# A ternary feed-forward stage: tile order, rounding engine and step-size scaling changed

## The edit

TensorE no longer runs a step as "four halves, transposes, down product" of `overlapped_twice`: slot s is written out as down product of tile s-3, gate, up and gate of tile s+1, transposes of tile s-2, last up half of tile s+1. ScalarE runs in slot s the silus of tile s, the scaling of tile s-1 and the copy of tile s-2. The rounding moves from VectorE to GpSimd for tiles 0 to 15, and stays on VectorE for the last two, behind the front of tile 17; `g` has three buffers in place of two. The scale of `w_down` goes into `dqu`, so that one operation gives the step size, which is used for the reciprocal and for the update of `H`: two small operations follow the maximum of a tile (step size, reciprocal) where there were four. All loops are unrolled. Of removed runs of lines, only the first and the last are shown.

```diff
--- before.py
+++ after.py
@@ -830,150 +830,157 @@
 
 def ternary_ffn(k, ps, xqT, dq):
     nc = k.nc
+    GB = 3
     with stage(k) as c:
         dqg = k.sb(c, "s5_gate_scale", [P, NT])
         dqu = k.sb(c, "s5_up_scale", [P, NT])
+        floor = k.sb(c, "s5_floor", [P, 1])
         sg = k.sb(c, "s5_silu", [P, 2, INNER])
-        g = k.sb(c, "s5_g", [P, 2, INNER])
+        g = k.sb(c, "s5_g", [P, GB, INNER])
         gq = k.sb(c, "s5_gq", [P, 2, INNER], BF16)
         gqT = k.sb(c, "s5_gqT", [P, 2, FM, P], BF16)
         am = k.sb(c, "s5_g_absmax", [P, 2])
-        rec = k.sb(c, "s5_g_inv_absmax", [P, 2])
...
-         done) = (k.sem("s5b_" + n) for n in names)
+        step_size, rec = k.sb(c, "s5_step_size", [P, NT]), k.sb(c, "s5_inv_step", [P, NT])
+        names = ("scales", "gate", "up", "silu", "g", "absmax", "step", "rec", "scaled", "rounded", "rounded_last", "turned",
+                 "gqT", "down", "done")
+        (scales, gate, up, silu, g_ready, absmax, step_ready, rec_ready, scaled, rounded, rounded_last, turned, gqT_ready,
+         down, done) = (k.sem("s5b_" + n) for n in names)
         block = c.enter_context(nc.Block())
         tp = [ps[:, 4 + p, :].bitcast(BF16).rearrange("p (m t) -> p m t", m=FM) for p in range(2)]
+        LAST = NT - 2
 
         @block.tensor
         def _(pe):
 
-            nc.tensor.sem_inc(silu, 2)
...
-                pe.wait_ge(gq_ready, t + 3)
+            def gate_half(t, h):
+                if t:
+                    pe.wait_ge(silu, 2 * t - 2 + h + 1)
+                for q in range(DM):
+                    last = nc.tensor.matmul(ps[:, 2 * h, :], xqT[:, q, P * t:P * t + P],
+                                            k.wq["w_gate"][:, q, 512 * h:512 * h + 512],
+                                            start=(q == 0), stop=(q == DM - 1))
+                last.then_inc(gate, 1)
+
+            def up_half(t, h):
+                if t:
+                    pe.wait_ge(g_ready, 2 * t - 2 + h + 1)
+                for q in range(DM):
+                    last = nc.tensor.matmul(ps[:, 2 * h + 1, :], xqT[:, q, P * t:P * t + P],
+                                            k.wq["w_up"][:, q, 512 * h:512 * h + 512],
+                                            start=(q == 0), stop=(q == DM - 1))
+                last.then_inc(up, 1)
+
+            def turn(t):
+                if t < LAST:
+                    pe.wait_ge(rounded, t + 1)
+                else:
+                    pe.wait_ge(rounded_last, t - LAST + 1)
+                if t >= 2:
+                    pe.wait_ge(gqT_ready, t - 1)
                 for m in range(FM):
-                    last = nc.tensor.transpose(tp[p][:, m, :], gq[:, p, m * P:m * P + P], k.identb[:])
+                    last = nc.tensor.transpose(tp[t % 2][:, m, :], gq[:, t % 2, m * P:m * P + P], k.identb[:])
                 last.then_inc(turned, 1)
+
+            def product(t):
                 pe.wait_ge(gqT_ready, t + 1)
-                pe.wait_ge(done, t + 1)
+                if t >= 2:
+                    pe.wait_ge(done, t - 1)
                 for m in range(FM):
-                    last = nc.tensor.matmul(ps[:, 6 + p, 0:D], gqT[:, p, m, :], k.wq["w_down"][:, m, :],
+                    last = nc.tensor.matmul(ps[:, 6 + t % 2, 0:D], gqT[:, t % 2, m, :], k.wq["w_down"][:, m, :],
                                             start=(m == 0), stop=(m == FM - 1))
                 last.then_inc(down, 1)
 
-            def step(new, middle, old):
...
-            overlapped_twice(pe, NT, 2, step)
+            for h in range(2):
+                gate_half(0, h)
+                up_half(0, h)
+            for s in range(NT + 3):
+                if 3 <= s <= NT:
+                    product(s - 3)
+                if s + 1 < NT:
+                    gate_half(s + 1, 0)
+                    up_half(s + 1, 0)
+                    gate_half(s + 1, 1)
+                if 0 <= s - 2 < NT:
+                    turn(s - 2)
+                if s + 1 < NT:
+                    up_half(s + 1, 1)
+                if s > NT:
+                    product(s - 3)
 
         @block.scalar
         def _(act):
-            act.wait_ge(scales, 2)
...
-            overlapped_twice(act, NT, 2, step)
+            act.wait_ge(scales, 3)
+            for s in range(NT + 2):
+                if s < NT:
+                    for h in range(2):
+                        act.wait_ge(gate, 2 * s + h + 1)
+                        if s >= 2:
+                            act.wait_ge(g_ready, 2 * s - 4 + h + 1)
+                        nc.scalar.activation(sg[:, s % 2, 512 * h:512 * h + 512], ps[:, 2 * h, :], ACT.Silu,
+                                             scale=dqg[:, s:s + 1]).then_inc(silu, 1)
+                if 0 <= s - 1 < NT:
+                    t = s - 1
+                    act.wait_ge(rec_ready, t + 1)
+                    nc.scalar.activation(g[:, t % GB, :], g[:, t % GB, :], ACT.Copy,
+                                         scale=rec[:, t:t + 1]).then_inc(scaled, 1)
+                if s >= 2:
+                    t = s - 2
+                    act.wait_ge(turned, t + 1)
+                    if t >= 2:
+                        act.wait_ge(down, t - 1)
+                    nc.scalar.activation(gqT[:, t % 2], tp[t % 2], ACT.Copy).then_inc(gqT_ready, 1)
+
+        @block.gpsimd
+        def _(pool):
+            for t in range(LAST):
+                pool.wait_ge(scaled, t + 1)
+                if t >= 2:
+                    pool.wait_ge(turned, t - 1)
+                nc.gpsimd.tensor_scalar(gq[:, t % 2, :], g[:, t % GB, :], MAGIC, MAGIC, ALU.add,
+                                        ALU.subtract).then_inc(rounded, 1)
 
         @block.vector
         def _(dve):
             nc.vector.tensor_scalar(dqg[:], dq[:], k.wmean[:, 0:1], None, ALU.mult).then_inc(scales, 1)
-            nc.vector.tensor_scalar(dqu[:], dq[:], k.wmean[:, 1:2], None, ALU.mult).then_inc(scales, 1)
...
-                dve.wait_ge(gq_ready, t + 1)
+            nc.vector.tensor_scalar(dqu[:], dq[:], k.wmean[:, 1:2], k.wmean[:, 2:3], ALU.mult, ALU.mult).then_inc(scales, 1)
+            nc.vector.tensor_scalar(floor[:], k.wmean[:, 2:3], 1e-5, None, ALU.mult).then_inc(scales, 1)
+            dve.wait_ge(scales, 3)
+
+            def front(t):
                 for h in range(2):
-                    dve.wait_ge(silu, 2 * t + 2 + h + 1)
+                    dve.wait_ge(silu, 2 * t + h + 1)
                     dve.wait_ge(up, 2 * t + h + 1)
+                    if t >= GB:
+                        dve.wait_ge(rounded, t - GB + 1)
                     cols = slice(512 * h, 512 * h + 512)
-                    nc.vector.scalar_tensor_tensor(g[:, p, cols], ps[:, 2 * h + 1, :], dqu[:, ds(t, 1)], sg[:, p, cols],
...
-            overlapped_twice(dve, NT, 2, step)
+                    nc.vector.scalar_tensor_tensor(g[:, t % GB, cols], ps[:, 2 * h + 1, :], dqu[:, t:t + 1],
+                                                   sg[:, t % 2, cols], ALU.mult, ALU.mult).then_inc(g_ready, 1)
+                dve.wait_ge(g_ready, 2 * t + 2)
+                nc.vector.tensor_reduce(am[:, t % 2:t % 2 + 1], g[:, t % GB, :], AX.X, ALU.max,
+                                        apply_absolute_value=True).then_inc(absmax, 1)
+                dve.wait_ge(absmax, t + 1)
+                nc.vector.tensor_scalar(step_size[:, t:t + 1], am[:, t % 2:t % 2 + 1], floor[:], 1.0 / 127.0,
+                                        ALU.max, ALU.mult).then_inc(step_ready, 1)
+                dve.wait_ge(step_ready, t + 1)
+                nc.vector.reciprocal(rec[:, t:t + 1], step_size[:, t:t + 1]).then_inc(rec_ready, 1)
+
+            def back(t):
+                dve.wait_ge(down, t + 1)
+                nc.vector.scalar_tensor_tensor(k.H[:, t, :], ps[:, 6 + t % 2, 0:D], step_size[:, t:t + 1],
+                                               k.H[:, t, :], ALU.mult, ALU.add).then_inc(done, 1)
+
+            for s in range(NT):
+                front(s)
+                if s >= 3:
+                    back(s - 3)
+            for t in range(LAST, NT):
+                dve.wait_ge(scaled, t + 1)
+                if t >= 2:
+                    dve.wait_ge(turned, t - 1)
+                nc.vector.tensor_scalar(gq[:, t % 2, :], g[:, t % GB, :], MAGIC, MAGIC, ALU.add,
+                                        ALU.subtract).then_inc(rounded_last, 1)
+            for t in range(NT - 3, NT):
+                back(t)
```

More of the change, by code:

```diff
@@ L840, in ternary_ffn @@
         am = k.sb(c, "s5_g_absmax", [P, 2])
-        rec = k.sb(c, "s5_g_inv_absmax", [P, 2])
-        dqd = k.sb(c, "s5_down_scale", [P, NT])
-        names = ("scales", "gate", "up", "silu", "g", "steps", "rec", "scaled", "gq", "turned", "gqT", "down", "done")
-        (scales, gate, up, silu, g_ready, steps, rec_ready, scaled, gq_ready, turned, gqT_ready, down,
-         done) = (k.sem("s5b_" + n) for n in names)
```

(19 more changed lines are left out.)

## The computation

```python
def _weight_quant(w):
    scale = 1.0 / jnp.clip(jnp.mean(jnp.abs(w)), 1e-05)
    return jnp.clip(jnp.round(w * scale), -1.0, 1.0) / scale

def _act_quant(x):
    scale = 127.0 / jnp.clip(jnp.max(jnp.abs(x), axis=-1, keepdims=True), 1e-05)
    return jnp.clip(jnp.round(x * scale), -128.0, 127.0) / scale

def _bitlinear(x, w):
    return jnp.einsum('bsi,oi->bso', _act_quant(x), _weight_quant(w))

gate = jax.nn.silu(_bitlinear(x, w_gate))    # 256 -> 1024
up = _bitlinear(x, w_up)                     # 256 -> 1024
return _bitlinear(gate * up, w_down)         # 1024 -> 256
...
h = h + _L0_ffn_ref(_layernorm(h, axis=-1), L0_ffn_w_gate, L0_ffn_w_up, L0_ffn_w_down)
```

## Baseline

| what | value |
|---|---|
| median of 3 runs | 1195.83 us (1195.42 to 1197.19) |
| the profiled execution, its own time | 1197.19 us |
| span of its profile | 1195.4 us |
| first gate product of the stage starts | at 323.46 us |
| g of tile 0, 1 and 17 starts (L943) | at 326.70, 330.00 and 399.27 us |
| scaling of the last tile on ScalarE starts (L923) | at 405.31 us |
| last update of `H` in the stage ends (L965) | at 411.79 us |
| busy over the span: TensorE, VectorE, ScalarE, GpSimd | 83%, 61%, 48%, 42% |
| GpSimd busy between 326 and 395 us | 0.00 us |

### Its profile

One profiled execution on the slowest core, in us unless ns is written; L12 is line 12 of the kernel. 1 busy time (PEld: TensorE's weight loads), 2 busy tenths in 40 slices (PEclk: granted clock), 3 DMA queues, 4 the chain that ended last, 5 costly groups with the idle time before them and its releaser, 6 DMA issues. The chain is left out here.

```text
span 1195.4 us, 17940 instructions
## 1 busy us (share of the span) xinstructions
PE 988.1 (83%) x5434; PEld 782.7 (65%) x5434; DVE 731.5 (61%) x1565; ACT 569.3 (48%) x894; POOL 496.4 (42%) x408
## 2 busy tenths in 40 slices
PE   6959985996367598599999999977518999999996
PEld 2537763664134366477777777755417999999996
DVE  1565885563699633477777777748446555666541
ACT  0426992211577433356666666622505343455440
POOL 7020003442000054555556556512126777777663
PEclk9969996999599789599999999988658999999998
DMA  9400000000000001833453543211324433444422
GB/s 317 169 0 1 0 0 1 0 1 0 0 1 0 0 27 53 115 45 57 62 76 47 74 65 54 40 41 53 106 48 135 113 79 74 112 112 112 95 26 25
DMA packets 49693, 69.79 MB, mean 58 GB/s; under 512 B 10235, under 2 KB 41877, under 8 KB 47221
## 3 DMA queue, kind: packets, MB, share of 16 engines
q1 hardware_dynamic: 39542, 55.03, 20.2%
q0 software_dynamic: 10112, 14.27, 7.0%
HBM read 56.26 MB, written 13.01 MB: 58 GB/s over the span
## 5 line engine op out<-in xcount | busy, mean ns | idle before, releaser
L1247 PE MATMUL ps<-s_exp_and_cauchy,s_value_blocks 128*128 128x282 f32 x576 | 160.4, 416 | 3.3 <-issue 3.3
L1216 POOL TENSOR_TENSOR s_value_blocks<-s_values,head_sum 128x1024 f32<-128x1024 f32 x32 | 75.6, 2362 | 136.1 <-PE ps L1279 127.6
L1864 ACT ACTIVATE fT<-ps 128x360 f32<-128x360 f32 x128 | 62.6, 489 | 130.5 <-PE ps L1730 122.3
L1247 PEld LDWEIGHTS ps<-s_exp_and_cauchy,s_value_blocks 128*128 128x128 f32 x576 | 103.6, 192 | 26.1 <-issue 3.9
L1968 POOL DMA_INDIRECT out_dram<-s_out,s_out_row x48 | 84.4, 1759 | 63.1 <-DVE s_out L1928 55.3
L1730 PE MATMUL ps<-s_w_high,s_hidden_low 128*120 128x256 f32 x384 | 107.7, 280 | 0.0
L1730 PE MATMUL ps<-s_w_high,s_hidden_high 128*120 128x256 f32 x384 | 107.6, 280 | 0.0
L1730 PE MATMUL ps<-s_w_low,s_hidden_high 128*120 128x256 f32 x384 | 107.5, 280 | 0.0
L1774 DVE TENSOR_TENSOR s_hidden_low<-fT,s_hidden_high 128x360 fp32r<-128x360 f32 x64 | 73.0, 1150 | 38.0 <-ACT s_hidden_high L1865 37.9
L1235 PE MATMUL ps<-qT,s_key_blocks 128*128 (+1 forms) x576 | 84.2, 304 | 5.1 <-POOL s_key_blocks L1207 5.1
L1730 PE MATMUL ps<-s_xT_high,expert_w_high 128*128 128x360 f32 x256 | 87.3, 341 | 1.3 <-DVE s_xT_low L1903 1.3
(11 more groups left out here) (303 smaller groups left out, 2385.1 us busy)
## 6 DMA issues: line engine op xcount, KB each, us to landing
s_values<-values SPq DMA_DIRECT2D x128, 128.0 KB, 3.9
expert_w<-in_w_dram SPq DMA_DIRECT2D x8, 1024.0 KB, 5.3
s_w<-in_w_dram SPq DMA_DIRECT2D x8, 1024.0 KB
patches<-in_patches_dram SPq DMA_DIRECT2D x2, 1536.0 KB, 12.4
values<-s_v SPq DMA_DIRECT2D x6, 384.0 KB, 2.5
token_rows<-s_x SPq DMA_DIRECT2D x6, 384.0 KB, 2.8
out_dram<-H SPq DMA_DIRECT2D x6, 384.0 KB, 2.5
s_values<-values SPq DMA_DIRECT2D x128, 16.0 KB, 4.0
```

The costliest lines, as they stand in the source:

```text
L1216: nc.gpsimd.tensor_tensor(vb[:, n, 0:NKC - 1, :], v8[:, slot, 0:NKC - 1, cols], same_head, ALU.mult).then_inc(vb_ready, 1)
L1247: nc.tensor.matmul(o_pw, vb[:, n, j, :], pw[:, n, j, :], start=(j == 0), stop=(j == NKC - 1), skip_group_check=True)
L1864: nc.scalar.activation(hid[:, r % RING, :], ps[:, H_BANKS[r % NB], 0:HC], ACT.Silu)
```

## A guess before measuring

TensorE's order was taken to bound the stage, its loop falling from 4.33 to 3.90 us plus about 0.03. 14 steps (5.6 us), first steps (2.7) and tail (about 2) gave about 10 us: 1185.6 us, between 1181.0 and 1190.0.

## Timing with the edit

New time over old: 0.9937, so faster.

The changed kernel takes 1189.24 us, the median of seven runs (1184.29 to 1190.66), against 1195.83 us before (seven runs too, 1194.52 to 1197.19): a ratio of 0.9937, with an interval of 0.9918 to 0.9955. The gain is 6.6 us, where 10.2 us was forecast. Its profiled execution took 1189.24 us, with a span of 1187.4 us. That of the kernel before is the slowest of its seven, 1197.19 us, so the two profiles lie 8.0 us apart, more than the medians.

What follows compares the result with a forecast made beforehand.

Steps and rivals of the forecast that it cites:

- The loop as the limit: Ternary stage, per tile: transposes, copy, down product and four halves close 4.33 us; one up half leaves, 3.90 plus 0.03.
- 14 steps: Steady part of the ternary stage: each step 0.40 us shorter, together 5.6 us.
- VectorE's relief opens the way: Ternary stage: rounding (0.69) and about 0.3 leave VectorE, 4.20 to about 3.4 us per tile, without setting the period.
- The first steps: Stage's first three steps, no down product yet: VectorE's pace of about 3.1 us, not 3.3 then 4.33; 2.7 us gained.
- The tail: Stage's end: last scaling no longer behind a copy, last transposes no longer behind a down product; about 2 us gained.
- The rival that GpSimd's passes slow VectorE: Ternary stage: maximum and products stretch 1.2 us per tile, period 4.6, kernel about 1197 us or more; slower: chance 0.03.
- The total: Whole kernel: steps, start and tail together about 10 us less, 1185.6 us; faster by over 0.2% with chance 0.94.

## Looking back

### Why the prediction was right in the stage and high in the total

The main cause of the faster time is TensorE's order in the ternary stage, on the condition that VectorE is relieved as well. With everything else of the change kept and only the old order put back, a tile took 4.39 us instead of 3.97, the stage 85.3 us instead of 78.3, and the kernel 1193.26 us, though VectorE then had 0.90 us per tile to spare. The stage took 88.3 us before the change, so about 7 of its 10 us hang on the order. The order alone gains nothing: put by itself into the kernel before, it made the stage 91.6 us long.

**The loop as the limit: right, with one link missing.** It was forecast that transposes, copy, down product and half products close a loop of 4.33 us, that one up half of 0.43 leaves it, and that the new period is about 3.93 us. It is 3.97 us, and 14 steps gave 5.12 us where 5.6 was forecast. In the rows of the steady part after the change, the path over the down product alone is 3.90 us. What closes at 3.97 is ScalarE's queue: the copy waits there for the transposes, the next silu stands behind the copy, g behind the silu, an up half behind g, and the transposes behind that. The forecast had this only as 0.03 us of waiting. That it is a loop of its own was seen when the down product alone was moved further back: that should have opened the loop, and a tile took 4.84 us, with TensorE waiting 1.26 us for a silu.

**VectorE's relief opens the way: half wrong.** VectorE was called nearly as tight as TensorE's loop, with 4.20 us busy of 4.33, and TensorE was said to idle only for the copy. The trace of before shows more: VectorE waited for nothing in the steady part, and the weight loads of the transposes waited for its rounding. It was a limit of its own at 4.33 us:

```profile
366.08 1.22 DVE L947 TENSOR_REDUCE s_g_absmax<-s_g 128x1 f32<-128x1024 f32 x1
...
367.94 0.68 DVE L960 TENSOR_SCALAR s_gq<-s_g 128x1024 bf16<-128x1024 f32 x1
...
368.68 0.52 PEld L876 LDWEIGHTS ps<-ident_bf,s_gq 128*128 128x128 bf16 x8 [0.25 <-DVE s_gq L960]
```

It was forecast that the rounding (0.69 us) and 0.3 us of small operations leave VectorE, and that this opens the way for the shorter loop. For that the rounding need not leave. With all roundings back on VectorE, the stage took 78.5 us against 78.3 and the kernel 1186.76 us. VectorE then needs 4.02 us per tile, against 4.33 before; from the start of the maximum to the start of the rounding, where two small operations stand in place of four, it is 1.6 us and was 1.9, which is the whole difference. The pass on GpSimd gains only the last 0.05 us per tile. In the end it costs part of that again, as the transposes of tile 15 wait 0.89 us for GpSimd. Put alone into the kernel before, with four small operations and the transposes two tiles behind the front, the order made the stage 3.3 us longer and the kernel 0.2% slower, because the transposes then wait for a rounding that VectorE has only just done, and the up half behind them holds VectorE up. Which other part of the change takes that wait away was not tried by itself.

**The first steps: too high.** 2.7 us was forecast. The steps of tiles 1 and 2 came at 3.0 us, as forecast, but the one of tile 3 took 4.34 us, since its silu stands behind the first copy, which waits 1.44 us for the transposes: 1.6 us in all.

**The tail: too low.** 2 us was forecast, 3.3 us measured. The last update ends 9.20 us after g of tile 17 starts, where it was 12.52. It was forecast that the last scaling no longer queues behind a copy and the last transposes no longer behind a down product. Before, the last scaling started 2.65 us after its reciprocal was done, held up by the copy ahead of it; after, a copy still stands ahead of it, but that one is over in time, and the scaling starts 0.04 us after its reciprocal. The last two tiles' transposes and down products run side by side. TensorE's granted clock in this end is 0.71 (395.0 to 400.2 us), where it was 0.50 (404.0 to 412.0 us) with TensorE standing still for each copy. The rows before, then after:

```profile
405.47 1.89 PE L881 MATMUL ps<-w_down_ternary,s_gqT 128*128 128x256 bf16 x8 [1.12 <-ACT s_gqT L911]
```
```profile
394.95 1.94 PE L881 MATMUL ps<-ident_bf,s_gq 128*128 128x128 bf16 x16
...
397.12 2.34 PE L889 MATMUL ps<-w_down_ternary,s_gqT 128*128 128x256 bf16 x16 [0.24 <-ACT s_gqT L931]
```

Eight down matmuls took 1.89 us, sixteen now take 2.34. The higher clock in the tail was no part of the forecast. The first steps were forecast 1.1 us too high, the 14 steps 0.5 us too high and the tail 1.3 us too low; that the stage's sum of about 10 us was met so closely is in part luck.

**The rival that GpSimd's passes slow VectorE: they don't here.** It was priced at 1.2 us per tile. A multiplication takes 746 ns before and after, a maximum 1220 ns before and after, with GpSimd busy 92% of the stretch. The Trainium skill, GPSIMD Engine Reference, Specifications, row on the SBUF interfaces, puts the contention down to VectorE instructions with two SBUF inputs or in a two-port mode. The trace agrees as far as it goes: the multiplication reads PSUM and one SBUF tensor, the maximum one SBUF tensor alone.

**The total: the step that failed is that the stage's gain reaches the end whole.** It was forecast that about 10 us less in the stage are about 10 us less for the kernel. The stage gave 10.05 us, and the median moved by 6.6. In the profile 3.2 us come back in `finish`, 400 us later: its updates of H span 35.2 us instead of 32.0, because TensorE's granted clock is 0.64 in a stretch where it was 0.86, and four matmuls take 1.91 us that took 1.03. The code there is the same. In a stretch of matmuls that starts at 826.63 us before and at 815.42 us after, the clock rises about 3 us later, counted from the stretch's first matmul.

The eight profiles of this study have only these two lengths: 32.0 to 32.1 us before, with the rounding back on VectorE, with the order alone, and with the GpSimd pass in other forms; 35.0 to 35.3 us after, with the old order, with the product moved and with the transposes moved. So the three kernels without GpSimd's pass have the short one, and of the five with it one does. A link with that pass isn't excluded by eight profiles, but a fixed one is unlikely, as one kernel's own times seem to show both: those of the changed kernel fall into two groups, 1184.3 to 1186.9 (three) and 1189.2 to 1190.7 (four), and the profiled execution, with the long `finish`, is the 1189.24 of the upper one.

That the lower group has the short `finish` is likely but was not profiled for this kernel; its mean is 10.5 us below the median before, close to the 10.2 us forecast. With the old order put back, the profiled run (long `finish`, 1195.84 us) also lies in the upper of two groups: seven runs took 1191.9 to 1193.8 us and three 1195.8 to 1197.4. So the median there belongs to the lower group and that of the changed kernel to the upper one, which is why they differ by only 4.0 us where the stages differ by 7.0; group against group the means differ by 7.5 and 6.8 us. Not every kernel splits so: with the product moved, the profiled run, with the long `finish`, is among the fastest of nine (1198.6 to 1201.1).

The Trainium skill, TensorE: Matmul & The Clock Gate, Part 1, says that the moment of the clock's rise varies from run to run of one kernel; the two lengths agree with it as far as they go. What decides which one a run gets was not settled. That the profile of after reached the stage 1.8 us earlier is likewise little of the change's doing: 1.3 of it arise in stages whose code is the same.

### What to carry to other kernels

Write the loop down across all engines' queues, not only the one that seems tight: an in-order queue that mixes a late item (the copy) with an early one of the next tile (the silu) ties the two together, and moving work that seemed harmless can lengthen that loop. A wait may be filled with independent work only if what stands ahead of that work is ready by itself; moving it behind something that depends on the same engine makes a new wait. And a gain of under 1% in one stage can be partly taken back by the clock's timing in a later one, so compare by stage as well as by the total.

### What the runs showed of the hardware

GpSimd's pass over 128 x 1024 float32 takes 3.63 us with two operations and 2.77 us with one, with bfloat16 or float32 as output alike; VectorE does the same rounding in 0.69 us. That is a factor of 5.3, and 0.84 ns per column for the second operation on GpSimd. The Trainium skill, GPSIMD Engine Reference, Engine selection, calls one-input operations on GpSimd roughly line-rate; the measurement differs, and it decides.

With the same instructions, a later rise of TensorE's granted clock made the `finish` stage 3.2 us longer, a quarter of a per cent of the kernel, which is half of what the whole change gained in the median.
